# Dense experts: where the second product waits for its gelu chunks

## The edit

The wait for the eighth gelu chunk in front of the second product is replaced by a wait for chunk f in front of the f-th matmul of the first half (r = 0). The second half has no such wait in either kernel.

```diff
                     if there(i, E):
                         pe.wait_ge(s_w2[par], 16 * (turn.half(0) + 1))
-                        pe.wait_ge(s_gelu, (i + 1) * FT)
                         for r in range(2):
                             at_least(pe, s_x, i * 2 + r - 1)
                             for f in range(FT):
+                                if r == 0:
+                                    pe.wait_ge(s_gelu, i * FT + f + 1)
                                 mm = pe.matmul(ps[0:S, 4 + r, 0:D], hT[par][:, f, r * S:(r + 1) * S],
                                                w2[par][:, f, :], start=(f == 0), stop=(f == FT - 1))
                             mm.then_inc(s_y, 1)
```

## What the kernel has to compute

```python
def _L2_ffn_ref(x, w1, b1, w2, b2):          # 8 experts, D 256, F 1024
    tokens = x.reshape(E, T, D)
    h = jnp.einsum('etd,edf->etf', tokens, w1) + b1[:, None, :]
    h = jax.nn.gelu(h)
    y = jnp.einsum('etf,efd->etd', h, w2) + b2[:, None, :]
    return y.reshape(B, S, D)
...
x = x + jnp.tanh(g_ffn[2]) * _L2_ffn_ref(_layernorm(x, axis=-1), ...)
```

## Baseline

| what | before |
|---|---|
| median of 3 runs | 1403.68 us (1402.47 to 1404.03) |
| the profiled execution: its time / its span | 1400.0 us / 1398.2 us |
| TensorE busy (matmul / weight load) | 1301.5 us (93%) / 971.4 us (69%) |
| VectorE busy | 1105.5 us (79%) |
| ScalarE busy | 694.5 us (50%) |
| second product (line 2021): matmul busy in the stage | 57.1 us in 256 records |
| mean granted TensorE clock | 0.975 of full speed |

### Its profile

The page is one execution under the profiler, slowest core; times in us unless marked ns, Lnnn a source line. Parts: engine busy times, 40 slices in busy tenths (PEclk is TensorE's granted clock), DMA queues, the critical chain, the costliest instruction groups (busy, mean ns, idle before and its releaser), DMA issues. The chain is left out here.

```text
span 1398.2 us, 36481 instructions
## 1 busy us (share of the span) xinstructions
PE 1301.5 (93%) x11864; PEld 971.4 (69%) x11864; DVE 1105.5 (79%) x3711; ACT 694.5 (50%) x1639; POOL 415.1 (30%) x580
## 2 busy tenths in 40 slices
PE   5999999889889999999899889999988998998998
PEld 3777878645457777776545568878877887985666
DVE  7798778678879998889678777677664886678997
ACT  2666767544345555555434356666663232442222
POOL 2333346435443344447134432332330000000000
PEclk8999999999999999999899999999999998999999
DMA  6544455231233333334011233333345551660000
GB/s 170 158 114 126 126 150 160 81 118 49 82 102 100 92 85 90 93 84 137 13 57 46 75 112 99 96 94 96 97 133 156 174 173 37 146 155 22 16 15 23
DMA packets 134457, 138.11 MB, mean 99 GB/s; under 512 B 38985, under 2 KB 121676, under 8 KB 134220
## 3 DMA queue, kind: packets, MB, share of 16 engines
q1 hardware_dynamic: 134332, 136.51, 34.5%
HBM read 100.98 MB, written 35.48 MB: 98 GB/s over the span
## 5 line engine op out<-in xcount | busy, mean ns | idle before, releaser
L1143 DVE TENSOR_REDUCE negm<-ps 112x1 f32<-112x375 f32 x512 | 260.4, 542 | 106.7 <-PE ps L1267 104.8
L1267 PE MATMUL ps<-kst,qst 96*112 96x375 f16 x768 | 231.5, 337 | 14.0 <-DVE negm L1143 8.4
L853 ACT ACTIVATE p<-ps 125x448 f32<-125x448 f32 x336 | 177.3, 543 | 110.8 <-PE ps L1295 72.1
L1282 PE MATMUL ps<-qst,kst 112*125 112x224 f16 (+1 forms) x1152 | 210.2, 264 | 8.3 <-POOL qst L822 4.3
L822 POOL TENSOR_TENSOR qst<-m_row,diag 16x448 f16<-16x448 f16 x128 | 130.3, 1046 | 280.7 <-ACT m_row L932 275.7
L1282 PEld LDWEIGHTS ps<-qst,kst 112*125 112x125 f16 (+1 forms) x1152 | 146.2, 138 | 44.1 <-issue 9.5
L1773 PE MATMUL ps<-fw,xs_e 128*128 128x512 f16 x672 | 162.2, 385 | 0.0
L1127 DVE TENSOR_SCALAR ps<-ps 125x448 f32<-125x448 f32 x192 | 120.3, 630 | 29.6 <-PE ps L1282 29.6
L1139 DVE CUSTOM_DVE_ANT_0 with_mask<-ps,mask_add 112x375 f16<-112x375 f32 x256 | 134.5, 546 | 9.7 <-issue 8.2
L1267 PEld LDWEIGHTS ps<-kst,qst 96*112 96x112 f16 x768 | 96.8, 131 | 46.2 <-DVE negm L1143 21.1
L1190 PE MATMUL ps<-wkv_split,ctxT 128*125 128x256 f16 x864 | 119.3, 274 | 1.1 <-DVE ks L1098 1.1
(11 more groups left out here) (262 smaller groups left out, 2504.0 us busy)
## 6 DMA issues: line engine op xcount, KB each, us to landing
k_split<-ks SPq DMA_DIRECT2D x48, 375.0 KB, 3.6
kst<-k_split SPq DMA_DIRECT2D x96, 187.5 KB, 2.9
fw<-in_w SPq DMA_DIRECT2D x16, 1024.0 KB, 7.3
qst<-q_split SPq DMA_DIRECT2D x96, 112.0 KB, 2.4
kst<-k_split SPq DMA_DIRECT2D x96, 93.8 KB, 2.6
stage<-in_ctxT SPq DMA_DIRECT2D x16, 375.0 KB, 3.9
rows<-x SPq DMA_DIRECT2D x48, 112.9 KB, 2.2
q_split<-qs SPq DMA_DIRECT2D x96, 56.0 KB, 2.4
```

Source lines behind the costliest of these rows:

```text
L853: act.activation(p[p_of[hg]][kt], ps[0:KR, BK_ST + n % 2, 0:4 * S], ACT.Exp).then_inc(s_exp, 1)
L1143: dve.tensor_reduce(g.negm[1 - par][:, h:h + 1], scored, AX_X, ALU.max, negate=True).then_inc(s_max, 1)
L1267: mm = pe.matmul(ps[0:S, BK_S + h % 2, 0:SK], g.q_stack[q][0:96, h, :], g.k_stack[q][0:96, h // 2, :], start=True, stop=True)
L1282: mm = pe.matmul(bank[:, 2 * r * S:2 * (r + 1) * S], g.k_stack[par][0:rows, pr, kt * KR:(kt + 1) * KR], g.q_stack[par][0:rows, 2 * pr:2 * ...
```

## On the chip

The kernel needs nearly the same time, 0.41% less.

The changed kernel took 1399.21 us (median), the kernel before 1404.12 us in the same comparison; the ratio is 0.9959 with a 95% interval of 0.9943 to 0.9975, which is 3.5 to 8.0 us less. One of the 13 executions of the changed kernel took 3226.06 us; it counts in the median but not in the ratio, which is taken over the other executions and is not the quotient of the two medians. The likeliest time of the prediction was 1401.0 us.

What follows compares the result with a forecast made beforehand. The prediction took TensorE to bound the dense-expert stage. It counted 2.5 us back (3.5 for the whole hole), charged 0 to 0.5 us for waits, and stated about 2.7 us gained: 1401.0 us, range 1399.6 to 1403.0 us.

Steps and rivals of the forecast that it cites:

- TensorE sets the pace of the stage, and the hole between the transposes and the second product is on the path: Dense-expert stage: TensorE's loop runs back to back except one hole per turn, 7 times, 3.5 us in all.
- The chunks are ready in time when each is waited for: Second product: chunks 0 to 6 were ready before; chunk 7 comes some 3 us after the start, past its gelu.
- The new waits cost 0 to 0.5 us: Second product: seven waits per expert added between matmuls, charged 0 to 0.5 us in all.
- The way to a slower kernel that was feared most: Second product: each wait exposes up to 0.18 us of weight load per chunk, 11 us, about 1412 us; slower 0.06.
- VectorE's slack covers the faster pace: Steady experts: VectorE waits 1.55 us for the transposes, so it can follow a faster TensorE.
- 0.36 us come back per turn, 2.5 us in all, 3.5 at most: Gain for seven experts, from the eighth expert's 6.90 us against 7.26 us with the hole; whole hole 3.5 us.
- The eighth expert: Has the wq/wk product before its second product and no hole; 6.90 us between load ends showed how much returns.
- The bound of 3.5 us: Gain if the whole hole on TensorE before the second product came back, over its 7 occurrences.
- The sum of about 2.7 us, 1401.0 us: Whole program: forecast gain from closing the hole, after the charge for added waits, and the likeliest time.
- The range of 1399.6 to 1403.0 us: Whole program: the span given around the likeliest time of 1401.0 us.
- The chances: Whole program: faster by over 0.2% 0.46, within 0.2% 0.48, slower 0.06.

## Review

### Why the prediction was wrong: the mechanism held, the hole was priced too low

The main cause of the gain is that TensorE's hole in front of the second product closed: seven turns of the dense-expert stage, one per expert, went from 13.9 to 13.35 us, which took 3.8 us off the stage in both traces of the changed kernel.

- **TensorE sets the pace of the stage, and the hole between the transposes and the second product is on the path:** right. With the hole widened by 3.8 us (one more wait in front of the second product) the stage grew by 3.76 us and the program from 1404.37 to 1408.27 us.
- **The chunks are ready in time when each is waited for:** right. The last gelu starts with the second product's loads and takes 0.45 us, and its chunk is needed some 3 us in. After the change no idle time is left in front of those loads, and TensorE's matmuls, busy for 27.35 of 28 us before (1094 to 1122 us), fill all 28.
- **The new waits cost 0 to 0.5 us:** right, at zero. With the seven waits per expert added and the old one kept, the stage (from the second expert's transposes to the last second-product load) took 105.81 against 105.82 us; with a single wait moved behind five matmuls in place of the eight, it gained the same 3.81 us. The way to a slower kernel that was feared most, that each wait keeps the next weight load from running ahead, does not happen where the semaphore is already met.
- **VectorE's slack covers the faster pace:** right. From the second expert's transposes on, TensorE stands idle in front of no transpose in the changed kernel, so it waits for no rows from VectorE. VectorE's own wait for the transposes, 1.55 us in one turn before, is gone in that turn.
- **0.36 us come back per turn, 2.5 us in all, 3.5 at most:** wrong, and this is the step that failed. It measured 0.54 us a turn on average (3.81 / 7), 3.8 us in all. The eighth expert was taken as the yardstick of a start without a hole: its loads end 6.90 us behind the loads in front, against 7.26 us where the hole is. But there the wq/wk product stands in front, with 256 columns per matmul in place of the transposes' 112, and the loads behind it take 6.87 us in place of 6.75; they still do after the change, while the other seven show 6.75. All of this difference lies in the first six loads (1.26 against 1.14 us). Against the right yardstick, a turn of the changed kernel, the loads end 6.70 us behind the transposes' loads (1123.62 to 1130.32) and not 6.90 us, and 7.26 - 6.70 is 0.56 us. The bound of 3.5 us, the summed idle time of the loads, was 0.3 us too low as well. Before, the first load started 0.31 us after the transposes' last matmul ended (1123.09 to 1123.40); after, it starts 0.26 us ahead of that end. The late wait thus cost its own 0.31 us and the 0.26 us of overlap with the work in front, together 0.57 us. The loads alone, without the ends of matmuls (which the trace models), give the same: 0.52 us of idle time, and 0.05 us by which the first load now starts before the transposes' last load ends (1123.57 against 1123.62).

The Trainium skill's "TensorE: Matmul & The Clock Gate", Part 2 ("What happens when you issue a matmul"), says that a weight load is pulled ahead of matmuls in flight, where the row groups do not conflict or the load goes to the background weight buffer, so that the next tile's weights load while this one's matmul runs. The trace agrees, with the 0.26 us by which the load starts before the matmuls in front end once the wait is met.

- **The sum of about 2.7 us, 1401.0 us:** not what its terms give. 2.5 us less 0 to 0.5 us is 2.0 to 2.5 us; 2.7 lies between that and the 3.5 us taken as the most.
- **The range of 1399.6 to 1403.0 us:** too narrow. With 3.8 us in place of 2.7 the sum would have been 1403.68 - 3.8 = 1399.9 us, inside it. The measured 1399.21 us lies 0.7 us below that, while single executions of the kernel before spread from 1398.79 to 1409.02 us. The chances, 0.46 for faster by over 0.2% and 0.48 for within 0.2%, leaned to the wrong side, if by little, by the same mis-sized term: 3.8 us are 0.27%, and the measured interval is 0.25 to 0.57%. That the ratio's middle, 5.8 us, exceeds the stage's 3.8 us is not explained by anything in the stage; its interval holds 3.8 us. In a second comparison, where the changed kernel's mean time was again 5.8 us shorter, its executions had a mean granted clock of 0.9734 and those of the kernel before 0.9714. Among the latter the time falls by 0.78 us for each 0.001 of the clock, so some 1.6 us of the 5.8 go with the clock, by this estimate. At equal granted clock the changed kernel there came to -4.9 us and the one with a single late wait to -3.1 us. Whether a further microsecond lies elsewhere stays open.

### What to carry to other kernels

On the engine that sets the pace, price a late wait by the turn and not by the idle row: it costs the idle time plus the overlap that the next weight load would have had with the work in front (here 0.31 + 0.26 us). A wait for all parts of a buffer can be cut into one per part, or moved behind the first few matmuls, as long as the parts are ready in order; here that cost nothing that the stage shows (0.0 us for 56 waits). Take the yardstick for a start without a hole from the same neighbours; another shape in front changed the time by itself here (6.87 in place of 6.75 us).

### What the runs showed that I had not expected

**The stretch repeats to 0.01 us, the program does not.** From the load of the second expert's transposes to the end of the last second-product load, the stage took 102.01 us in all three traces without the hole and 105.82 and 105.81 us in the two with it as before, while executions of one kernel differ by up to 12 us (1399.33 to 1411.32 us before). Much of that spread goes with the mean granted TensorE clock: over the 32 executions of the kernel before in the second comparison the two have a correlation of -0.81, and the extremes are 1399.33 us at 0.977 and 1411.32 us at 0.969.

**Where it happens can be seen.** The last product of the program (line 2618 before, 2619 after) in the kernel before and in a second trace of the changed kernel, first the timeline, then the windows (busy us, then PEclk, DMA share, GB/s):

```profile
1392.61 2.86 PE L2618 MATMUL ps<-wd,hT 128*128 128x256 f32 x12 [0.96 <-ACT hT L2511]
1395.51 0.48 DVE L2576 SCALAR_TENSOR_TENSOR packed<-ps,gates,packed 128x256 f32<-128x256 f32 x1 [4.00 <-PE ps L2618]
...
1392.60:1395.60 3.00, 2.86 (x12) 2.20 (x12) 0.10 (x1) 0.00 (x0) 0.00 (x0) 1.00 0.13 41
```

```profile
1391.24 4.54 PE L2619 MATMUL ps<-wd,hT 128*128 128x256 f32 x12 [0.96 <-ACT hT L2512]
1395.82 0.48 DVE L2577 SCALAR_TENSOR_TENSOR packed<-ps,gates,packed 128x256 f32<-128x256 f32 x1 [5.69 <-PE ps L2619]
...
1391.20:1395.90 4.70, 4.54 (x12) 3.40 (x12) 0.08 (x1) 0.00 (x0) 0.00 (x0) 0.64 0.09 28
```

The same twelve records took 2.86 us at a granted clock of 1.00 (2.4 GHz) and 4.54 us at 0.64, part of it at 1.2 GHz, after the same idle time of 0.96 us on TensorE. That is 1.7 us of the program's end, nearly half of what the change brings. It does not come from the change: the first trace of the changed kernel has 2.86 us there, as before.
